# A Mamba block and a routed expert layer: one table set for exp and ln, the first statistics on VectorE, a row sum taken from the residual addition, and small casts in another form

## The chip, the cores and the metric

The kernel runs on one core of a Trainium2 chip. A core has five engines that run their own instruction streams and meet through semaphores: TensorE (PE, matrix products and transposes into the PSUM banks), VectorE (DVE), ScalarE (ACT), GpSimd (POOL) and SyncE (SP, which here only issues DMAs). The metric is the time on the device of one launch, in microseconds.

## The reference

The input x is 8 sequences of 1024 tokens of 512 numbers, in float32. What is computed is, cut to its core:

```python
n  = layernorm(x)
xz = n @ in_proj_w.T;  x_ssm, z = split(xz)
xc = silu(causal_conv4(x_ssm) + conv_b)
B, C, d = split(xc @ x_proj_w.T)            # 16, 16, 1 columns
delta = softplus(d);  A = -exp(A_log)
h[t] = exp(delta[t] * A) * h[t-1] + delta[t] * B[t] * xc[t]
y[t] = h[t] . C[t]
x1 = x + ((y + D * xc) * silu(z)) @ out_proj_w.T
n2 = layernorm(x1)
p  = softmax(n2 @ router_w.T + router_b)     # 8 experts, the best 2 are kept
out = x1 + sum over the best 2 of weight_k * (n2 @ expert_w[k])
```

## The kernel before

The 8192 tokens are cut into 16 blocks of 512. One iteration `j` works on four things at once: the scan of block `j`; what follows the scan for block `j - 1` (`post`: gate, out projection, residual, second norm, router, sorting of the rows by expert); what prepares block `j + 1` (`prep`: first norm, projections, convolution, softplus); and, in groups of two blocks, the expert products of earlier rows and the gathering of their results. Iteration -1 only prepares the first block.

The scan is cut into 16 states times 4 groups of 128 channels, 64 steps. In each, ACT writes the decay exp(delta * A) into a PSUM bank (`decay`, L930), POOL has made `u` = xc times a row of delta * B for two groups at once (L786), and DVE runs the recurrence (L1094). PE transposes the result (L1265), and DVE adds it, weighted by C, into `acc` (L1102). Two or three of the eight banks serve as a ring for the decays.

The order of everything else around these 64 steps is a table of places (`POST`, `PREP`, `EXPERTS` and others): each entry is a place between 0 and 67 in the iteration, and every engine walks the same sorted list and issues what is its own. Each engine works strictly in this order, so an instruction that waits holds back all that stands behind it on its engine. SP walks the list too and issues most DMAs from one queue: the rows of delta * B (`b_ring`), x, the rows for the experts and the stores.

The steps that the change touches:

- `norm_stat` (L944 to L957): for a tile of 128 tokens, ACT sums the row by a Copy with a second result, scales the sum to minus the mean, and sums the squares about it; POOL's `norm_rstd` makes veps, rstd and shift of two tiles (L772 to L776), and ACT applies them (L972).
- `stat2` (L958 to L968): the same for the second norm, on x1. The addition that makes x1, `residual`, is DVE's (L1149).
- `dt_exp` (L1016 to L1023): softplus as abs, exp and ln, three passes of ACT over one tile; DVE's `dt_plus` (L1127) adds max(d, 0), and `b_scale` (L1133) follows. ACT reads its functions from a table set, and a load of a set is put ahead of each function that isn't in the active one.
- `silu_x` (L1007) and `silu_z` (L1011): silu of the convolution and of the gate, on ACT, with decays before and behind.
- `gate_top` (L1159 to L1169), `row_of` (L1192) and `new_group` (L1194 to L1231): DVE on 8 to 128 numbers a partition: the indices of the two best experts are cast and compared with the lanes, the target rows are cast to integers, and every second block a table of expert tiles is made.

Of the kernel before, what the change touches and what calls it, by code (L numbers as in the profile page):

```python
# [5 lines left out]
def mamba_moe_kernel(nc, x, in_w, conv_w, conv_b, xp_w, a_log, d_param, out_w,  # L6
# [17 lines left out]
    E = expert_w.shape[0]  # L24
# [7 lines left out]
    TOP = 2  # L32
# [11 lines left out]
    for i in range(3):  # L44
        g = len(GROUPS) - 3 + i
# [6 lines left out]
    REGION = E * CAP  # L52
# [309 lines left out]
    with ctx:  # L362
        def sb(name, shape, dt=fp32):
            return ctx.enter_context(nc.sbuf_tensor(name, shape, dt))

        def sem(name):
            return ctx.enter_context(nc.semaphore(name))
# [13 lines left out]
        ones = sb("ones", [P, E])  # L381
        lane = sb("lane", [P, E])
        tile_at = sb("tile_at", [P, 2])
# [4 lines left out]
        total = sb("total", [P, Q])  # L388
        spread = sb("spread", [P, Q])
# [23 lines left out]
        x1 = sb("x1", [P, Q, D])  # L413
# [10 lines left out]
        top_lane = sb("top_lane", [P, Q, TOP])  # L424
# [22 lines left out]
        tiles_i = sb("tiles_i", [P, E], i32)  # L447
        tiles_f = sb("tiles_f", [P, E])
# [3 lines left out]
        row_f = sb("row_f", [P, 1])  # L452
        tile_row = [sb(f"tile_row{i}", [P, 1], i32) for i in range(2)]
# [34 lines left out]
        total_ready = sem("total_ready")  # L488
        stat_ready = sem("stat_ready")
# [26 lines left out]
        total2_ready = sem("total2_ready")  # L516
# [30 lines left out]
        GATE_STEPS, WEIGHT_STEPS, TABLE_STEPS = 2 * Q + 2, 15, 14  # L547
# [191 lines left out]
        def _(pool):  # L739
# [5 lines left out]
            nc.gpsimd.memset(minus_one[:], -1.0).then_inc(const_step, 1)  # L745
            nc.gpsimd.memset(mask_before[0][:, 0, :], 0.0).then_inc(const_step, 1)
# [8 lines left out]
            pool.wait_ge(const_step, 11)  # L755
# [6 lines left out]
            pool.wait_ge(const_step, 14)  # L762
# [141 lines left out]
        def _(act):  # L904
# [6 lines left out]
            nc.scalar.dma_start(b_router[:], router_b.rearrange("(a n) -> a n", a=1).to_broadcast([P, E])).then_inc(weights_loaded, 16)  # L911
            act.wait_ge(zeros_ready, 1)
            zeros = x_out[:, 0, :].rearrange("p (a d) -> p a d", a=1)
            squared = [0, 0]

            def steps_of(j, half, pair, steps):
                p, r = j + 1, j - 1
                for s in steps:
# [25 lines left out]
                    elif s[0] == "norm_stat":  # L944
                        q = s[1]
                        if p == 0:
                            act.wait_ge(first_loaded[q], 16)
                        else:
                            act.wait_ge(x_loaded[q % 2], 16 * (2 * (p - 1) + q // 2 + 1))
# [3 lines left out]
                        act.wait_ge(total_ready, p * Q + q + 1)  # L953
# [4 lines left out]
                    elif s[0] == "stat2":  # L958
# [4 lines left out]
                        nc.scalar.activation(square[:], x1[:, q, :], ACT.Copy, accum_out=total2[:, q:q + 1]).then_inc(total2_ready, 1)  # L963
                        act.wait_ge(total2_ready, r * Q + q + 1)
# [37 lines left out]
                    elif s[0] == "silu_x":  # L1002
                        for c in range(C):
                            wait_used(act, j, ("project", c))
                            if c == 0 and half == 0:
                                act.wait_ge(edge_added, j // 2 + 1)
                            nc.scalar.activation(xc[:, 1 - half, c, :], xc[:, 1 - half, c, :], ACT.Silu, bias=b_conv[:, c:c + 1]).then_inc(xc_ready, 1)  # L1007
                    elif s[0] == "silu_z":
                        of = j + s[2]
                        wait_used(act, j, ("z_project", C - 1, s[2]))  # L1010
                        nc.scalar.activation(sz[:, of % 2], sz[:, of % 2], ACT.Silu).then_inc(sz_ready, 1)  # L1011
                    elif s[0] == "xp_evict":
# [62 lines left out]
        def _(dve):  # L1075
            nc.vector.memset(x_out[:, 0, :], 0.0).then_inc(zeros_ready, 1)
            dve.wait_ge(const_step, 14)

            def steps_of(j, half, pair, steps):
                p, r = j + 1, j - 1  # L1080
                for s in steps:
# [14 lines left out]
                    elif s[0] == "h_sum" and s[1] > 0:  # L1096
# [6 lines left out]
                                                       in1=acc[:, q, :], op0=ALU.mult, op1=ALU.add).then_inc(summed, 1)  # L1103
                    elif s[0] == "conv":
# [40 lines left out]
                    elif s[0] == "residual":  # L1145
# [3 lines left out]
                        nc.vector.tensor_tensor(out=x1[:, q, :], in0=ps[:], in1=x1[:, q, :], op=ALU.add).then_inc(free, 1)  # L1149
# [9 lines left out]
                    elif s[0] == "gate_top":  # L1159
                        dve.wait_ge(gate_step, r * GATE_STEPS + 2 * Q)  # L1160
                        wait(dve, mask_ready, r)
                        nc.vector.tensor_copy(top_lane[:], top_at[:, :, 0:TOP]).then_inc(gate_step, 1)  # L1162
                        nc.vector.tensor_tensor(out=below_top[:], in0=top_logit[:], in1=top_logit[:, :, 0:1].to_broadcast([P, Q, 8]),
                                                op=ALU.subtract).then_inc(below_ready, 1)
                        dve.wait_ge(gate_step, r * GATE_STEPS + 2 * Q + 1)
                        first = GROUP_OF[r][1] * Q
                        nc.vector.tensor_tensor(out=pick[:, first:first + Q], in0=lane[:].rearrange("p (q k e) -> p q k e", q=1, k=1).to_broadcast([P, Q, TOP, E]),
                                                in1=top_lane[:].rearrange("p q (k a) -> p q k a", a=1).to_broadcast([P, Q, TOP, E]),
# [5 lines left out]
                    elif s[0] == "row_of":  # L1174
# [17 lines left out]
                        nc.vector.tensor_copy(row_at[:, tiles, :], row_f32[:, tiles, :]).then_inc(rows_ready, 1)  # L1192
                    elif s[0] == "new_group":
                        g = s[1]  # L1194
                        base = g * TABLE_STEPS
                        count = [0]

                        def link(ins):
                            count[0] += 1
                            ins.then_inc(table_step, 1)  # L1200
                            dve.wait_ge(table_step, base + count[0])

                        dve.wait_ge(fill_ready, g + 1)
                        link(nc.vector.tensor_scalar(tiles_i[:], fill[:], -P, None, ALU.bitwise_and))
# [12 lines left out]
                        link(nc.vector.tensor_scalar(past[:, 0, :], tiles_to[:], tile_at[:, 0:1], None, ALU.is_le))  # L1217
# [3 lines left out]
                        link(nc.vector.tensor_scalar(tile_expert[g % 2][:], passed[:, 0:1], float(E - 1), None, ALU.min))  # L1221
                        link(nc.vector.scalar_tensor_tensor(out=row_f[:], in0=passed[:, 0:1], scalar=float(CAP), in1=passed[:, 1:2],
                                                            op0=ALU.mult, op1=ALU.subtract))
                        nc.vector.tensor_scalar(tile_row[g % 2][:], row_f[:], tile_at[:, g % 2:g % 2 + 1], float((g % 2 + 1) * REGION - P),
                                                ALU.add, ALU.min).then_inc(table_step, 1)
# [9 lines left out]
        def _(pe):  # L1235
            pe.wait_ge(const_step, 14)
# [181 lines left out]
```

## Time and profile before

| | |
|---|---|
| median of 3 runs | 2710.67 us (2710.31 to 2716.07) |
| the profiled execution | 2706.66 us, span 2704.8 us |
| busy PE / DVE / ACT / POOL | 84% / 81% / 62% / 66% of the span |
| mean granted TensorE clock | 0.946 of full speed |
| table loads of ACT | 97, 1283 ns each |

The profile is one execution. A row of a group names the line of the kernel, the engine, the operation, what it writes and reads by the program's names (`bank<-ident,h`), shape and count, then its busy time in us and the mean of one in ns, then the idle time of the engine just ahead of it and who ended it. Rows of a timeline give start and duration in us. In the chain of waits each piece is what released the next one, followed back from the end. "Issue" is time in which the engine waited for nothing that the profile shows.

### The profile page before, as it was taken

How to read it: one execution, taken by the hardware profiler on the slowest of the kernel's cores; microseconds unless marked ns; L12 is line 12 of the kernel's file. 1: busy time of each engine (PE TensorE's matmuls, PEld its weight loads, DVE VectorE, ACT ScalarE, POOL GpSimd, SP SyncE). 2: the span in 40 equal slices, each digit the busy share in tenths (PEclk: the TensorE clock that was granted, in tenths of full speed). 3: DMA queues.
4: the chain of work that ended last, by engine and by line, in shares of the span. 5: the costliest groups of instructions: out<-in, count | busy, mean ns of one | idle time of the engine just before them, and what ended most of it. 6: DMA issues, size and time to landing. Idle time of an engine off the chain costs nothing.

```text
span 2704.8 us, 34829 instructions
## 1 busy us (share of the span) xinstructions
PE 2265.1 (84%) x9510; PEld 1308.8 (48%) x9510; DVE 2192.0 (81%) x2888; ACT 1689.7 (62%) x3057; POOL 1792.0 (66%) x1354
## 2 busy tenths in 40 slices
PE   5667777798988888798988889798988889798986
PEld 2435443455545454455545455454545455455432
DVE  1798989899898989899898989989898989878200
ACT  4656575667676686667676676667676676555321
POOL 0556676657576776768686776768686776758351
PEclk9778788899999999999998999999999999999998
DMA  2773421324234454435444444435344353447785
GB/s 92 274 278 110 138 93 43 103 74 133 83 121 116 123 151 111 141 102 160 110 144 123 115 153 110 144 102 168 110 134 136 106 155 106 138 140 195 209 230 144
DMA packets 192572, 366.29 MB, mean 135 GB/s; under 512 B 22912, under 2 KB 22912, under 8 KB 192384
## 3 DMA queue, kind: packets, MB, share of 16 engines
q1 hardware_dynamic: 144272, 263.26, 30.3%
q0 software_dynamic: 28672, 67.13, 11.5%
q10 hardware_dynamic: 19440, 33.69, 3.4%
q8 instruction: 83, 1.36, 0.2%
q14 instruction: 105, 0.86, 0.1%
HBM read 212.73 MB, written 151.26 MB: 135 GB/s over the span
## 4 chain that ended last, share of the span: by engine, by line
PE 32%; DVE 17%; POOL 14%; issue 11%; ACT 5%; DMA 2%; SPq 0%; DVEq 0%; POOLq 0%; ACTq 0%
PE bank L1250 12%; PE bank L1254 11%; PE bank L1265 7%; DVE h L1094 7%; POOL u L786 7%; DVE acc L1102 6%; ACT bank L930 2%; POOL sz L810 2%; DVE xc L1115 2%; PE bank L1245 1%; ACT L930 1%; POOL x_out L884 1%; DVE top_lane L1162 1%; DMA xe<-row_scratch 1%; ACT L1023 1%
## 5 line engine op out<-in xcount | busy, mean ns | idle before, releaser
L786 POOL TENSOR_TENSOR u<-xc,b_ring 128x1024 f32<-128x1024 f32 x512 | 1232.9, 2428 | 605.7 <-DVE h L1094 477.0
L930 ACT ACTIVATE bank<-dt,neg_a 128x512 f32<-128x512 f32 x1024 | 698.0, 687 | 489.3 <-DVE h L1094 434.9
L1265 PE MATMUL bank<-ident,h 128*128 128x128 f32 x4096 | 631.4, 288 | 224.2 <-DVE h L1094 114.4
L1265 PEld LDWEIGHTS bank<-ident,h 128*128 128x128 f32 x4096 | 503.1, 148 | 541.3 <-issue 202.5
L1094 DVE TENSOR_TENSOR_SCAN h<-bank,h_last,u 128x512 f32<-128x512 f32 x512 | 653.4, 1278 | 105.7 <-ACT bank L930 75.2
L1094 DVE TENSOR_TENSOR_SCAN h<-bank,u 128x512 f32<-128x512 f32 x512 | 623.2, 1220 | 110.0 <-ACT bank L930 71.8
L1102 DVE SCALAR_TENSOR_TENSOR acc<-bank,ct,acc 128x512 f32<-128x512 f32 x960 | 699.1, 729 | 6.0 <-PE bank L1265 5.5
L1250 PE MATMUL bank<-w_exp,xeT 128*128 x764 | 375.3, 614 | 51.6 <-ACT xeT L1063 19.2
L1254 PE MATMUL bank<-w_exp,xeT 128*128 x764 | 361.0, 595 | 0.0
L1250 PE MATMUL bank<-xnT,w_in 128*128 128x512 f32 x512 | 257.0, 626 | 21.7 <-DVE acc L1102 19.0
L1254 PE MATMUL bank<-xnT,w_in 128*128 128x512 f32 x512 | 243.3, 598 | 0.0
L1254 PEld LDWEIGHTS bank<-w_exp,xeT 128*128 128x128 f32 x764 | 141.3, 192 | 153.7 <-issue 153.7
L1250 PEld LDWEIGHTS bank<-w_exp,xeT 128*128 128x128 f32 x764 | 133.1, 193 | 169.3 <-issue 168.9
L1115 DVE SCALAR_TENSOR_TENSOR xc<-bank,w_conv,xc 128x511 f32<-128x511 f32 (+2 forms) x192 | 141.1, 741 | 32.2 <-ACT edge L993 31.9
L1070 ACT ACTIVATE ye<-bank 128x512 f32<-128x512 f32 x165 | 96.4, 584 | 101.8 <-PE bank L1254 91.4
L884 POOL DMA_INDIRECT x_out<-result_scratch,rows_of x88 | 143.4, 1630 | 24.8 <-DMA x_out<-result_scratch,rows_of 11.0
L1063 ACT ACTIVATE xeT<-bank 128x512 f32<-128x512 f32 x191 | 110.7, 587 | 77.7 <-PE bank L1265 58.8
L1250 PEld LDWEIGHTS bank<-xnT,w_in 128*128 128x128 f32 x512 | 91.5, 199 | 106.9 <-issue 73.5
L1254 PEld LDWEIGHTS bank<-xnT,w_in 128*128 128x128 f32 x512 | 91.4, 193 | 81.9 <-issue 81.9
L1250 PE MATMUL bank<-w_out,sz 128*128 128x512 f32 x256 | 123.4, 605 | 3.1 <-POOL sz L810 3.1
L1265 PE MATMUL bank<-ident,xe 128*128 128x128 f32 x660 | 104.3, 282 | 24.4 <-DMA xe<-row_scratch 23.7
L1254 PE MATMUL bank<-w_out,sz 128*128 128x512 f32 x256 | 120.4, 592 | 0.0
(156 smaller groups left out, 2305.7 us busy)
## 6 DMA issues: line engine op xcount, KB each, us to landing
b_ring<-b_scratch SPq DMA_DIRECT2D x256, 256.0 KB, 3.7
xe<-row_scratch SPq DMA_DIRECT2D x165, 256.0 KB, 3.0
result_scratch<-ye SPq DMA_DIRECT2D x165, 256.0 KB, 2.8
row_scratch<-x_out ACTq DMA_DIRECT2D x32, 1024.0 KB, 5.6
x<-in_x SPq DMA_DIRECT2D x66, 256.0 KB, 4.6
x_scratch<-x SPq DMA_DIRECT2D x64, 256.0 KB, 2.1
xn<-in_x SPq DMA_DIRECT2D x62, 256.0 KB, 3.2
x_out<-x_scratch SPq DMA_DIRECT2D x44, 256.0 KB, 3.7
```

Source lines behind the costliest of these rows:

```text
L786: nc.gpsimd.tensor_tensor(out=u[:, at:at + 2, :], in0=xc[:, half, 2 * k:2 * k + 2, :], in1=b_ring[:, n % ROWS:n % ROWS + 1, :].to_broadcas ...
L810: nc.gpsimd.tensor_tensor(out=sz[:, 1 - half, c, :], in0=xc[:, 1 - half, c, :], in1=sz[:, 1 - half, c, :], op=ALU.mult).then_inc(y_gated, 1)
L884: nc.gpsimd.indirect_dma_start(x_out[:, q % 2, :], None, res_dram[g % 3][:, :], bass.IndirectOffsetOnAxis(ap=rows_of[g % 3][:, pos * Q + q ...
L930: nc.scalar.activation(decay_bank(j, n, c)[:], dt[:, half, :], ACT.Exp, scale=neg_a[:, c, n:n + 1]).then_inc(decay_ready, 1)
L1063: nc.scalar.activation(xeT[:, tile % 2], ps[:].rearrange("p (k t) -> p k t", k=C), ACT.Copy).then_inc(free, 1)
L1070: nc.scalar.activation(ye_of(tile), ps[:], ACT.Copy).then_inc(free, 1)
L1094: nc.vector.tensor_tensor_scan(out=h[:, n % 2, c, :], data0=decay_bank(j, n, c)[:], data1=u[:, g % UR, :], initial=first, op0=ALU.mult, op ...
L1102: nc.vector.scalar_tensor_tensor(out=acc[:, q, :], in0=hT_bank(k)[:], scalar=ct[:, ip, q, m:m + 1], in1=acc[:, q, :], op0=ALU.mult, op1=AL ...
L1115: nc.vector.scalar_tensor_tensor(out=xc[:, 1 - half, c, away:T], in0=ps[:, 0:T - away], scalar=w_conv[:, c, EDGE - away:TAPS - away], in1= ...
L1250: nc.tensor.matmul(ps, left(k), right(k), start=(k == 0), stop=False)
L1254: last = nc.tensor.matmul(ps, left(k), right(k), start=False, stop=(k == C - 1))
L1265: last = nc.tensor.transpose(ps[:, k * P:(k + 1) * P], tile(k), ident[:])
```

## The change

Four edits; the table of places is the same.

- One table set. ACT loads the set `natural_log_exp_and_others` at the start, `silu_and_others` ahead of each silu step (ahead of its waits) and the first set again behind it. Loads by hand take the place of the automatic ones.
- The first statistics. For the four tiles of block 0, DVE takes mean and variance with bn_stats and bn_aggr and scales them to minus the mean and the sum of squares; ACT skips these steps.
- The second norm's row sums. The residual addition becomes a scalar_tensor_tensor (bank times 1, plus x) with the row sum as second result; ACT's Copy pass over x1 is gone. DVE now waits, ahead of it, for the scaled mean of the same tile of the block before.
- Small casts and operations with a number. The cast of the two best indices is left out, the comparison reads them as integers. The other casts become additions of zeros, and the operations with a number (AND, is_le, min) take a tile of constants as second input.

```diff
@@ norm_stat on ACT
                         if p == 0:
-                            act.wait_ge(first_loaded[q], 16)
-                        else:
-                            act.wait_ge(x_loaded[q % 2], 16 * (2 * (p - 1) + q // 2 + 1))
+                            squared[0] += 1
+                            continue
+                        act.wait_ge(x_loaded[q % 2], 16 * (2 * (p - 1) + q // 2 + 1))
@@ stat2 on ACT
-                        nc.scalar.activation(square[:], x1[:, q, :], ACT.Copy, accum_out=total2[:, q:q + 1]).then_inc(total2_ready, 1)
-                        act.wait_ge(total2_ready, r * Q + q + 1)
                         nc.scalar.activation(mean2[:, q:q + 1], total2[:, q:q + 1], ACT.Copy, scale=-1.0 / D).then_inc(mean2_ready, 1)
@@ silu_x and silu_z on ACT
+                        nc.scalar.preload_act_table_set("silu_and_others")
                         for c in range(C):
...
+                        nc.scalar.preload_act_table_set("natural_log_exp_and_others")
@@ DVE
+                    elif s[0] == "norm_stat" and p == 0:
+                        q = s[1]
+                        dve.wait_ge(first_loaded[q], 16)
+                        nc.vector.bn_stats(out=first_stat[:, q, :], in_=xn_of(p, q)).then_inc(first_half, 1)
+                        dve.wait_ge(first_half, q + 1)
+                        nc.vector.bn_aggr(out=first_mv[:, q, :], in_=first_stat[:, q, :]).then_inc(first_mv_ready, 1)
+                        dve.wait_ge(first_mv_ready, q + 1)
+                        nc.vector.tensor_scalar(mean[:, q:q + 1], first_mv[:, q, 0:1], -1.0, None, ALU.mult).then_inc(mean_ready, 1)
+                        nc.vector.tensor_scalar(spread[:, q:q + 1], first_mv[:, q, 1:2], float(D), None, ALU.mult).then_inc(stat_ready, 1)
@@ residual
-                        nc.vector.tensor_tensor(out=x1[:, q, :], in0=ps[:], in1=x1[:, q, :], op=ALU.add).then_inc(free, 1)
+                        wait(dve, mean2_ready, (r - 1) * Q + q + 1)
+                        nc.vector.scalar_tensor_tensor(out=x1[:, q, :], in0=ps[:], scalar=1.0, in1=x1[:, q, :], op0=ALU.mult, op1=ALU.add,
+                                                       accum_out=total2[:, q:q + 1]).then_inc(free, 1)
@@ gate_top
-                        nc.vector.tensor_copy(top_lane[:], top_at[:, :, 0:TOP]).then_inc(gate_step, 1)
                         nc.vector.tensor_tensor(out=below_top[:], in0=top_logit[:], in1=top_logit[:, :, 0:1].to_broadcast([P, Q, 8]),
                                                 op=ALU.subtract).then_inc(below_ready, 1)
-                        dve.wait_ge(gate_step, r * GATE_STEPS + 2 * Q + 1)
...
-                                                in1=top_lane[:].rearrange("p q (k a) -> p q k a", a=1).to_broadcast([P, Q, TOP, E]),
+                                                in1=top_at[:, :, 0:TOP].rearrange("p q (k a) -> p q k a", a=1).to_broadcast([P, Q, TOP, E]),
@@ new_group (and five more of this kind)
-                        link(nc.vector.tensor_scalar(tiles_i[:], fill[:], -P, None, ALU.bitwise_and))
-                        link(nc.vector.tensor_copy(tiles_f[:], tiles_i[:]))
+                        link(nc.vector.tensor_tensor(out=tiles_i[:], in0=fill[:], in1=whole_tiles[:], op=ALU.bitwise_and))
+                        link(nc.vector.tensor_tensor(out=tiles_f[:], in0=tiles_i[:], in1=mask_before[0][:, 0, :], op=ALU.add))
```

How the order of instructions stands at the places that matter. First ACT at the softplus of one block, before (`dt` is the softplus's input and result, `sp` its working tile, `bank` a PSUM bank):

```order
L1028 ACTIVATE ct<-bank 128x64
L930 ACTIVATE bank<-dt,neg_a 128x512 x2
L1019 ACTIVATE sp<-bank 128x512
L1021 ACTIVATE sp<-sp 128x512
L1023 ACT_TABLE_LOAD
L1023 ACTIVATE sp<-sp 128x512
L930 ACT_TABLE_LOAD
L930 ACTIVATE bank<-dt,neg_a 128x512 x2
```

And the same place after:

```order
L1038 ACTIVATE ct<-bank 128x64
L938 ACTIVATE bank<-dt,neg_a 128x512 x2
L1029 ACTIVATE sp<-bank 128x512
L1031 ACTIVATE sp<-sp 128x512
L1033 ACTIVATE sp<-sp 128x512
L938 ACTIVATE bank<-dt,neg_a 128x512 x2
```

The two loads are gone and nothing else has moved. Next DVE where the two best experts are compared with the lanes (`gate_top`), before:

```order
L1102 SCALAR_TENSOR_TENSOR acc<-bank,ct,acc 128x512
L1162 CAST top_lane<-top_at 128x8
L1163 TENSOR_TENSOR below_top<-top_logit 128x32
L1167 TENSOR_TENSOR pick<-lane,top_lane 128x64
L1094 SCALAR_TENSOR_TENSOR h<-bank,h_last,u 128x512
```

and after:

```order
L1112 SCALAR_TENSOR_TENSOR acc<-bank,ct,acc 128x512
L1183 TENSOR_TENSOR below_top<-top_logit 128x32
L1186 TENSOR_TENSOR pick<-lane,top_at 128x64
L1104 SCALAR_TENSOR_TENSOR h<-bank,h_last,u 128x512
L1112 SCALAR_TENSOR_TENSOR acc<-bank,ct,acc 128x512
```

The cast is gone, and `below_top` stands first in its place. Last the start of DVE's stream, after; before, the MEMSET was followed by the convolution (L1115) at once:

```order
L1086 MEMSET x_out 128x512
L1117 BN_STATS first_stat<-xn 128x6
L1119 BN_AGGR first_mv<-first_stat 128x2
L1121 TENSOR_SCALAR mean<-first_mv 128x1
L1122 TENSOR_SCALAR spread<-first_mv 128x1
L1117 BN_STATS first_stat<-xn 128x6
```

Four such groups of four stand there, one for each tile of block 0, and ACT's stream begins with its table load and the application of the first norm.

## Rows read from the trace of the kernel before

**Rows 1.** The page: busy time of each engine, and the chain that ended last, by engine.
```profile
PE 2265.1 (84%) x9510; PEld 1308.8 (48%) x9510; DVE 2192.0 (81%) x2888; ACT 1689.7 (62%) x3057; POOL 1792.0 (66%) x1354
...
PE 32%; DVE 17%; POOL 14%; issue 11%; ACT 5%; DMA 2%; SPq 0%; DVEq 0%; POOLq 0%; ACTq 0%
```

**Rows 2.** The chain of waits, 1034.5 to 1189 us: start us, us, what.
```profile
1132.68 1.96 PE bank L1250 x4
...
1176.27 0.81 PE bank L1245 x8
```

**Rows 3.** Busy us of each engine in three stretches of that block (first its length).
```profile
1034.50:1048.00 13.50, 11.17 (x43) 5.86 (x42) 13.50 (x20) 5.90 (x12) 7.45 (x13) 1.00 0.19 58
...
1060.50:1077.10 16.60, 14.69 (x59) 7.65 (x58) 14.30 (x17) 11.98 (x20) 14.26 (x8) 1.00 0.57 153
...
1132.70:1176.30 43.60, 43.57 (x187) 25.46 (x187) 36.00 (x48) 31.92 (x67) 30.00 (x22) 1.00 0.48 133
```

**Rows 4.** Groups by line (busy us, mean ns | idle before), and one of DVE's waits.
```profile
L930 ACT ACT_TABLE_LOAD x47 | 60.3, 1283 | 0.8
...
L1162 DVE CAST top_lane<-top_at 128x8 f32<-128x8 uint32 x16 | 29.1, 1816 | 0.0
...
L1204 DVE TENSOR_SCALAR tiles_i<-fill 128x8 int32<-128x8 int32 x9 | 11.1, 1229 | 0.0
...
L1094 DVE TENSOR_TENSOR_SCAN h<-bank,h_last,u 128x512 f32<-128x512 f32 x512 | 653.4, 1278 | 105.7 <-ACT bank L930 75.2 <-PE bank L1265 12.6 <-POOL u L786 8.0
...
DVE dt L1127 <- issue: 16.4, 13, 1.5
```

**Rows 5.** Timeline of ACT and DVE at one softplus: start us, us [idle before].
```profile
1063.71 1.28 ACT L1023 ACT_TABLE_LOAD   x1
...
1065.00 0.63 ACT L1023 ACTIVATE sp<-sp 128x512 f32<-128x512 f32 x1
...
1065.65 1.28 ACT L930 ACT_TABLE_LOAD   x1
...
1065.73 0.69 DVE L1127 SCALAR_TENSOR_TENSOR dt<-bank,sp 128x512 f32<-128x512 f32 x1 [1.31 <-issue]
...
1067.67 1.22 DVE L1094 TENSOR_TENSOR_SCAN h<-bank,u 128x512 f32<-128x512 f32 x1 [0.48 <-ACT bank L930]
```

**Rows 6.** Groups by line: second norm's row sums on ACT, the residual on DVE.
```profile
L963 ACT ACTIVATE square<-x 128x512 f32<-128x512 f32 x64 | 39.7, 621 | 15.8 <-DVE x L1149 14.9
...
L963 ACT ACTIVATION_READ_ACCUMULATOR square<-x 128x1 f32 x64 | 12.1, 188 | 0.0
...
L1149 DVE TENSOR_TENSOR x<-bank,x 128x512 f32<-128x512 f32 x64 | 44.1, 689 | 42.7 <-PE bank L1254 42.6
```

**Rows 7.** Timeline of POOL and DVE in two places of another block.
```profile
861.06 2.52 POOL L786 TENSOR_TENSOR u<-xc,b_ring 128x1024 f32<-128x1024 f32 x1
...
862.51 0.17 DVE L1156 MAX8 top_logit<-logit 128x8 f32<-128x8 f32 x1
...
882.26 2.35 POOL L786 TENSOR_TENSOR u<-xc,b_ring 128x1024 f32<-128x1024 f32 x1 [3.75 <-DVE h L1094]
...
882.74 1.90 DVE L1162 CAST top_lane<-top_at 128x8 f32<-128x8 uint32 x1
```

**Rows 8.** Timeline of the head, and the issue of w_in with us to landing.
```profile
4.71 1.28 ACT L952 ACT_TABLE_LOAD   x1 [4.71 <-DMA xn<-in_x]
...
17.81 0.19 POOL L772 TENSOR_SCALAR veps<-spread 128x2 f32<-128x2 f32 x1 [6.66 <-ACT square L956]
...
19.08 1.52 ACT L972 ACTIVATE x<-x,shift,rstd 128x512 f32<-128x512 f32 x2 [1.36 <-POOL shift L776]
...
22.65 3.75 PE L1250 MATMUL bank<-xnT,w_in 128*128 128x512 f32 x4 [0.73 <-issue]
...
w_in<-in_in_w SPq DMA_DIRECT2D x2, 1024.0 KB, 8.0
```

**Rows 9.** What POOL waited for: us in total, times, longest us.
```profile
POOL u L786 <- DMA b_ring<-b_scratch: 126.8, 21, 46.5
```

More of the change, by code:

```diff
@@ L388, in mamba_moe_kernel @@
         total = sb("total", [P, Q])
+        first_stat = sb("first_stat", [P, Q, 6])
+        first_mv = sb("first_mv", [P, Q, 2])
         spread = sb("spread", [P, Q])
@@ L447, in mamba_moe_kernel @@
         tiles_i = sb("tiles_i", [P, E], i32)
+        whole_tiles = sb("whole_tiles", [P, E], i32)
         tiles_f = sb("tiles_f", [P, E])
@@ L452, in mamba_moe_kernel @@
         row_f = sb("row_f", [P, 1])
+        row_limit = sb("row_limit", [P, 2])
         tile_row = [sb(f"tile_row{i}", [P, 1], i32) for i in range(2)]
@@ L488, in mamba_moe_kernel @@
         total_ready = sem("total_ready")
+        first_half = sem("first_half")
+        first_mv_ready = sem("first_mv_ready")
         stat_ready = sem("stat_ready")
@@ L545, in mamba_moe_kernel @@
         stored = [sem(f"stored{i}") for i in range(2)]
-        GATE_STEPS, WEIGHT_STEPS, TABLE_STEPS = 2 * Q + 2, 15, 14
+        GATE_STEPS, WEIGHT_STEPS, TABLE_STEPS = 2 * Q + 1, 15, 14
         EDGE_STEPS = 5
@@ L745, in _ @@
             nc.gpsimd.memset(minus_one[:], -1.0).then_inc(const_step, 1)
+            for k in range(2):
+                nc.gpsimd.memset(row_limit[:, k:k + 1], float((k + 1) * REGION - P)).then_inc(const_step, 1)
+            nc.gpsimd.memset(whole_tiles[:], -P).then_inc(const_step, 1)
             nc.gpsimd.memset(mask_before[0][:, 0, :], 0.0).then_inc(const_step, 1)
@@ L754, in _ @@
                            allow_small_or_imprecise_dtypes=True).then_inc(const_step, 1)
-            pool.wait_ge(const_step, 11)
+            pool.wait_ge(const_step, 14)
             nc.gpsimd.affine_select(out=ident[:], in_=ident[:], compare_op=ALU.not_equal, fill=1.0, base=0,
@@ L761, in _ @@
                                     pattern=[[0, P]], channel_multiplier=1).then_inc(const_step, 1)
-            pool.wait_ge(const_step, 14)
+            pool.wait_ge(const_step, 17)
             def steps_of(j, half, pair, steps):
@@ L1076, in _ @@
             nc.vector.memset(x_out[:, 0, :], 0.0).then_inc(zeros_ready, 1)
-            dve.wait_ge(const_step, 14)
+            dve.wait_ge(const_step, 17)
             def steps_of(j, half, pair, steps):
@@ L1191, in steps_of @@
                         dve.wait_ge(row_summed, r + 1)
-                        nc.vector.tensor_copy(row_at[:, tiles, :], row_f32[:, tiles, :]).then_inc(rows_ready, 1)
+                        nc.vector.tensor_tensor(out=row_at[:, tiles, :], in0=row_f32[:, tiles, :],
+                                                in1=mask_before[0][:, 0, :].rearrange("p (q k) -> p q k", q=Q), op=ALU.add).then_inc(rows_ready, 1)
                     elif s[0] == "new_group":
@@ L1216, in steps_of @@
                             done_tiles(dve, rows_stored, FIRST_TILE[g - 1])
-                        link(nc.vector.tensor_scalar(past[:, 0, :], tiles_to[:], tile_at[:, 0:1], None, ALU.is_le))
+                        link(nc.vector.scalar_tensor_tensor(out=past[:, 0, :], in0=tiles_to[:], scalar=tile_at[:, 0:1], in1=ones[:, 0:E],
+                                                            op0=ALU.is_le, op1=ALU.mult))
                         link(nc.vector.scalar_tensor_tensor(out=past[:, 1, :], in0=tiles_to[:], scalar=tile_at[:, 0:1], in1=tiles_f[:],
@@ L1220, in steps_of @@
                         link(nc.vector.tensor_reduce(passed[:], past[:], AX.X, ALU.add))
-                        link(nc.vector.tensor_scalar(tile_expert[g % 2][:], passed[:, 0:1], float(E - 1), None, ALU.min))
+                        link(nc.vector.scalar_tensor_tensor(out=tile_expert[g % 2][:], in0=passed[:, 0:1], scalar=float(E - 1), in1=ones[:, 0:1],
+                                                            op0=ALU.min, op1=ALU.mult))
                         link(nc.vector.scalar_tensor_tensor(out=row_f[:], in0=passed[:, 0:1], scalar=float(CAP), in1=passed[:, 1:2],
                                                             op0=ALU.mult, op1=ALU.subtract))
-                        nc.vector.tensor_scalar(tile_row[g % 2][:], row_f[:], tile_at[:, g % 2:g % 2 + 1], float((g % 2 + 1) * REGION - P),
-                                                ALU.add, ALU.min).then_inc(table_step, 1)
+                        nc.vector.scalar_tensor_tensor(out=tile_row[g % 2][:], in0=row_f[:], scalar=tile_at[:, g % 2:g % 2 + 1],
+                                                       in1=row_limit[:, g % 2:g % 2 + 1], op0=ALU.add, op1=ALU.min).then_inc(table_step, 1)
                         dve.wait_ge(table_step, base + TABLE_STEPS)
@@ L1235, in _ @@
         def _(pe):
-            pe.wait_ge(const_step, 14)
+            pe.wait_ge(const_step, 17)
             def take(j, key):
```

7 lines of the change are left out of this document (4 added, 3 removed).

## The prediction, made before the changed kernel was run

> **What bounds the kernel now.** I read the page first [rows 1]: no engine fills the span (PE 84%, DVE 81%), and the chain of waits is PE for 32%, DVE 17%, POOL 14%, ACT 5%. So the work is a loop that changes hands, and the question is who holds it where. The token blocks repeat every 150 to 155 us. I took one of them (1034.5 to 1189.0 us), followed the chain of waits through it, and then asked for each engine's busy time between the points where the chain changes engine. The chain starts in DVE's scans, runs through POOL's gate weights, through ACT's softplus and back to DVE. From 1132.7 to 1176.3 us, 43.6 us long, every piece of it is a PE piece; two of them are shown [rows 2]. In that stretch PE is busy 43.57 of 43.60 us, while DVE, ACT and POOL have 7.6, 11.7 and 13.6 us to spare; between 1034.5 and 1048.0 it is DVE that is full and PE that has 2.3 us to spare; between 1060.5 and 1077.1 both wait for each other and PE has 1.9 us to spare [rows 3]. So the same microsecond taken off ACT or DVE is worth everything or nothing, depending on the stretch.
>
> **The change, part by part.**
>
> *Table sets.* ACT loads 97 tables before (47 of them ahead of decays [rows 4]); the order of the changed kernel has 65, one at the start and four a block. The load between exp and ln of the softplus is gone, and the one behind ln. The two around each silu stay. So 32 x 1.28 = 41 us leave ACT. What that is worth is read at one softplus [rows 5]. The first load (1063.71) stands ahead of ln; DVE's L1127, which needs ln, idled 1.31 us and started at 1065.73. (The idle time is called "issue", but it ends 0.1 us after ln does.) The second load (1065.65) stands ahead of the next decay, for which the scan at 1067.67 waited 0.48 us. ACT gets 2.57 us earlier there, but DVE has work of its own between, so DVE gains 1.31 + 0.48 = 1.79 us. L1127's waits of this kind are 16.4 us in 13 places [rows 4]; with 13 x 0.48 = 6.2 us behind them, 22.6 us. Late next is PE: it has 1.9 us of idle time in the stretch for the 1.79 us asked [rows 3], and it works in a fixed order. I take 80%, 18 us; the bounds are 0 and 22.6. Ahead of the first block both loads lie alone on the path: 2.6 us more.
>
> By the Trainium skill (ScalarE: Activation LUTs, "What ACT_TABLE_LOAD costs") a switch takes 1283 ns and then some 1380 ns of drain. The trace agrees with the first and shows nothing of the second: ln begins at 1065.00, 0.01 us after a load of 1.28 us that began at 1063.71, and ends at 1065.63, 0.02 us ahead of the next [rows 5]. With the drain, ACT would get another 2.8 us at each softplus, and DVE could use none of it.
>
> *Row sums of the second norm.* ACT loses a pass of 621 ns and its accumulator read of 188 ns, 64 times [rows 6], 52 us. All of these stand in the stretch that PE fills, so I count 0. If PE were not what ends there, at most 4 x 0.81 = 3.2 us a block could come back, 48 us in 15 blocks; that is the other end. DVE pays for it: the addition of 689 ns [rows 6] becomes a form with a second result, which must be read out; bounded below by that addition with ACT's 188 ns behind it (+0.19 us, 0.8 us a block), above by a scan's 1278 ns with the same (+0.78 us, 3.1 us a block) [rows 4, 6]. DVE has 7.6 us to spare in this stretch [rows 3], so either costs 0 there; without that cover it would be 12 to 50 us over 64 additions. I take the lower price, since reading a bank and a tensor is what the addition does already. The new wait, on the mean2 of one block earlier, is some 150 us old when it is asked; behind it stand DVE's scans, and they never see it.
>
> The Trainium skill (Vector Engine (DVE) Microarchitecture Reference, "Points that are easy to get wrong") warns that such a form with two SBUF sources that aren't bf16 runs at half speed. Here one source is a PSUM bank, so by the rule it shouldn't; even if it did, the price would lie inside the bounds above.
>
> *No small casts.* The cast L1162 takes 1816 ns in the mean and the AND at L1204 1229 ns [rows 4], both for 8 numbers a partition. The timeline says why: POOL's u runs from 882.26 to 884.61, the cast starts at 882.74 and ends at 884.64 [rows 7]. It is held until u ends. 15 of 16 casts are held so, 15 x 1.73 = 26 us above the 0.17 us of a small instruction, and the ANDs cost 9 x 1.06 = 9.5 us above it: 35 us, all in stretches that DVE fills, with PE room of 2.3 us [rows 3]. Does the hold go with the cast? What stands in its place now is a tensor_tensor (below_top, then pick), and in place of the AND by a number a tensor_tensor too, each with both inputs in SBUF. A MAX8 with one input in SBUF passed in 0.17 us at 862.51, under a u that ran from 861.06 to 863.58 [rows 7]. No row shows an instruction with two SBUF inputs under a u. So the value lies between 35 us and nothing but the 0.1 us by which the old cast kept pick waiting behind u's end (15 x 0.1 = 1.5 us). MAX8 and the cast both read one small SBUF tensor, and only one is held: it is the way of reading that decides, and an instruction with two SBUF inputs has to read a second stream. I take the lower end, 1.5 us, and know that it is the least certain term.
>
> The Trainium skill (SBUF — State Buffer, "SBUF: two separate sides") has a rule on this: a VectorE instruction in a two-port mode, or with two SBUF inputs against a GpSimd operation that reads SBUF, needs a port pair that only one of them can have, and the other waits. The held cast agrees with it, and the MAX8 as well. By the rule the new forms give nothing; by a reading in which only casts are held they give the 35 us.
>
> *First statistics on DVE.* ACT does the first four tiles one after the other, from their landing at 4.71 us on; POOL's second veps follows at 17.81, the second pair is applied at 19.08 and the first projection starts at 22.65 [rows 8]. DVE is idle all that time. bn_stats isn't in the trace; its price lies between the 689 ns of an addition over 512 columns and a scan's 1278 ns [rows 4, 6], and three small ones of 0.17 us with their gaps come behind it: 1.3 us a tile, at worst 1.9. That gives the two veps at 7.4 and 10.0. From veps to apply it is 1.3 us, from apply through transposes and evictions to the next step 3.5 to 3.6 us (17.81 to 19.08 to 22.65). So ACT applies the first pair at 8.7, is free for the second at 12.2 instead of 19.08, and the projection starts at 15.8. w_in is issued twice in the first 4 us and lands 8.0 us later [rows 8], so it is there. Gain 6.8 us, at worst 5; it needs no cover.
>
> **Sum** against the profiled execution (2706.66 us, span 2704.8): 18 + 2.6 + 0 + 1.5 + 6.8 = 29 us. The median of the runs shown is 2710.67, 4 us above that execution; 29 us off the median give **2682 us**. By the bounds of these terms alone it lies between 2665 and 2700.
>
> **The rivals.**
> - *The new forms pass under u.* For it: MAX8 passes. Against: they read two streams. It gives 35 us more, nine tenths of it through PE's room of 2.3 us: 2682 - 32 = 2650.
> - *PE takes the softplus gain.* For it: PE is the fullest engine and has only 1.9 us there. Against: in that very stretch the chain runs through ACT and DVE. 18 us fall away: 2700.
> - *Slower: the b rows come late.* POOL's u has waited 126.8 us for b_ring's transfers, 46.5 us of it once, at the start [rows 9]. These loads stand in SP's single queue behind others. If the new pace shifts them so that each of 256 comes 0.25 us later, 64 us are added: 2682 + 64 = 2746; from 0.12 us a load on the kernel is slower than before. Against: these waits are only 21, and the scans change their pace by 1 to 2%.
>
> **How the numbers follow.** Forecast 0.48, new forms pass 0.34, PE takes it 0.12, slower rival 0.06. The range is 2638 to 2700: its upper end is the third case, its lower end the second with the whole 35 us and some of the statistics' 48. Anything under 0.2% (5.4 us) can't be told from no change. Faster 0.89 (the first two cases and most of the third, which still has 11 us); same 0.05; slower 0.06.
>
> **What would show it.** 65 table loads; the dt addition without its 1.3 us wait; an accumulator read behind each residual, DVE dearer by 12 us or more there, and PE still full over 43 us. The instruction in the cast's place decides the largest term: 1.8 us for below_top is my forecast, 0.18 us the first rival, and likewise for the AND. The first projection near 16 us. I am wrong if u's waits for b_ring grow, if the stretch that PE fills gets shorter (then ACT's passes did count), or if exp in its new table set doesn't take the 0.69 us of before.

## The result and the profile of the changed kernel

The changed kernel takes 2679.55 us in the median of 4 runs (2678.04 to 2685.2), the kernel before 2710.49 us in the same rounds (4 runs, 2708.05 to 2716.07). The ratio is 0.9887 with a 95% interval of 0.9866 to 0.9908: 31 us faster, between 25 and 36. The forecast was 2682 us, 29 us faster. The profiled execution took 2679.27 us, its span is 2676.8 us, and the mean granted TensorE clock was 0.942 of full speed, against 0.946 before.

The page gives the busy times, as in [rows 1]:

```profile
PE 2268.0 (85%) x9510; PEld 1312.7 (49%) x9510; DVE 2189.0 (82%) x2952; ACT 1597.3 (60%) x2877; POOL 1792.5 (67%) x1357
...
PE 33%; POOL 21%; DVE 18%; issue 15%; ACT 4%; DMA 3%; SPq 0%; DVEq 0%; POOLq 0%; ACTq 0%
```

ACT lost 92 us of work and the kernel 31 us. DVE's busy time is the same to 3 us, and that is the first thing to see: the casts are gone, and their 29 us are not. The groups by line that the change touches (busy us, mean ns | idle before); the loads of L1015 and L1018 read like those of L1009:

```profile
L1183 DVE TENSOR_TENSOR below_top<-top_logit 128x32 f32<-128x32 f32 x16 | 29.0, 1814 | 0.0
...
L1224 DVE TENSOR_TENSOR tiles_i<-fill,whole_tiles 128x8 int32<-128x8 int32 x9 | 7.5, 835 | 0.0
...
L1146 DVE SCALAR_TENSOR_TENSOR dt<-bank,sp 128x512 f32<-128x512 f32 x16 | 11.0, 690 | 11.4 <-ACT sp L1033 11.1
...
L1169 DVE SCALAR_TENSOR_TENSOR x<-bank,x 128x512 f32<-128x512 f32 x64 | 44.1, 688 | 58.4 <-PE bank L1276 58.3
...
L1169 DVE DVE_READ_ACCUMULATOR x<-bank,x 128x1 f32 x64 | 5.3, 83 | 0.0
...
L1009 ACT ACT_TABLE_LOAD x16 | 20.5, 1283 | 0.3
...
L1021 ACT ACT_TABLE_LOAD x16 | 20.5, 1283 | 0.3
L919 ACT ACT_TABLE_LOAD x1 | 1.3, 1283 | 4.5 <-issue 4.5
```

Against [rows 4] and [rows 6]: the cast of 1816 ns is gone, and `below_top`, which now stands in its place, takes 1814 ns. There are 65 table loads, four times 16 and one. The addition behind the softplus has lost its "issue" wait of 16.4 us; what is left is the 11.1 us of the first block. The residual addition takes 688 ns as before, and the read of its second result 83 ns.

The timeline of one gate shows the first point best (start us, us, then the instruction; POOL and DVE, other rows left out):

```profile
1014.38 2.35 POOL L793 TENSOR_TENSOR u<-xc,b_ring 128x1024 f32<-128x1024 f32 x1 [3.62 <-DVE h L1104]
...
1014.86 1.92 DVE L1183 TENSOR_TENSOR below_top<-top_logit 128x32 f32<-128x32 f32 x1
```

POOL's `u` ends at 1016.73 and `below_top` at 1016.78: it is held as the cast was in [rows 7]. The two do not meet by chance: the row of `u` names DVE's scan as what it waited for (`<-DVE h L1104`), and that is the scan right ahead of `below_top`, with one addition between them. DVE itself starts the `u` that holds it, 0.5 us ahead of the held instruction in 15 of the 16 blocks, before the change and after. Then the stretch in which PE was full, as in [rows 3] (its length, then busy us of PE, PEld, DVE, ACT and POOL, the clock, the DMA share and GB/s):

```profile
1112.60:1156.20 43.60, 43.45 (x186) 25.37 (x186) 35.99 (x52) 29.40 (x60) 30.04 (x22) 1.00 0.49 133
```

PE is busy for all of it, and ACT works 2.5 us less in it for nothing. That the stretch has kept its length is seen in the chain of waits, which is PE's from 1112.72 to 1157.12 here, 44.4 us, and from 1132.68 to 1177.08 in the kernel before [rows 2]:

```profile
1112.72 1.96 PE bank L1272 x4
...
1156.31 0.81 PE bank L1267 x8
```

The head, as in [rows 8]:

```profile
3.89 0.69 DVE L1117 BATCH_NORM_STATS2 first_stat<-xn 128x6 f32<-128x512 f32 x1 [2.49 <-DMA xn<-in_x]
...
4.53 1.28 ACT L919 ACT_TABLE_LOAD   x1 [4.53 <-issue]
...
4.97 0.68 DVE L1117 BATCH_NORM_STATS2 first_stat<-xn 128x6 f32<-128x512 f32 x1
...
6.29 0.19 POOL L779 TENSOR_SCALAR veps<-spread 128x2 f32<-128x2 f32 x1 [3.39 <-DVE spread L1122]
...
7.66 1.52 ACT L978 ACTIVATE xn<-xn,shift,rstd 128x512 f32<-128x512 f32 x2 [1.85 <-POOL shift L783]
8.36 0.19 POOL L779 TENSOR_SCALAR veps<-spread 128x2 f32<-128x2 f32 x1 [0.80 <-DVE spread L1122]
...
14.64 3.75 PE L1272 MATMUL bank<-xnT,w_in 128*128 128x512 f32 x4 [0.73 <-issue]
```

The first projection starts 8.0 us earlier. POOL's wait for the rows of delta * B, the slower rival's sign [rows 9], has hardly moved:

```profile
POOL u L793 <- DMA b_ring<-b_scratch: 131.3, 22, 44.1
```

Something else has grown: POOL's share of the chain is 21% for 14%, and DVE's scans wait 37.1 us for `u` where they waited 26.4. Faster ACT and DVE come earlier to POOL's door too; how much of the gain stays there was not tested.

### The profile page after: what moved, and what is told of

Its sections match the earlier page's. It is cut to its first block, busy times and chain, and to the rows that moved or that the text cites. A ratio compares the mean times of both kernels' runs of the same rounds, so it can differ in the third digit from the quotient of the medians.

```text
span 2676.8 us, 34714 instructions
## 1 busy us (share of the span) xinstructions
PE 2268.0 (85%) x9510; PEld 1312.7 (49%) x9510; DVE 2189.0 (82%) x2952; ACT 1597.3 (60%) x2877; POOL 1792.5 (67%) x1357
## 4 chain that ended last, share of the span: by engine, by line
PE 33%; POOL 21%; DVE 18%; issue 15%; ACT 4%; DMA 3%; SPq 0%; DVEq 0%; POOLq 0%; ACTq 0%
PE bank L1272 12%; POOL u L793 12%; PE bank L1276 11%; DVE h L1104 8%; PE bank L1287 7%; DVE acc L1112 7%; DVE xc L1134 2%; POOL sz L817 2%; POOL x_out L891 2%; ACT bank L938 2%; PE bank L1267 1%; POOL row_scratch L878 1%; DMA xe<-row_scratch 1%; DMA result_scratch<-ye 1%; PE bank L1349 1%
## 5 line engine op out<-in xcount | busy, mean ns | idle before, releaser
L1104 DVE TENSOR_TENSOR_SCAN h<-bank,h_last,u 128x512 f32<-128x512 f32 x512 | 652.7, 1276 | 102.1 <-ACT bank L938 64.2
L1104 DVE TENSOR_TENSOR_SCAN h<-bank,u 128x512 f32<-128x512 f32 x512 | 621.6, 1216 | 104.3 <-ACT bank L938 61.0
```

Source lines behind the costliest of these rows:

```text
L1104: nc.vector.tensor_tensor_scan(out=h[:, n % 2, c, :], data0=decay_bank(j, n, c)[:], data1=u[:, g % UR, :], initial=first, op0=ALU.mult, op ...
```

## The experiments

Each kernel but the probe, which ran once, was timed in five rounds beside the kernel before, and the ratio to it is given with its 95% interval; 0.1% is 2.7 us. The first four make one part of the change each.

**The table set alone.** The hunks on ACT's `preload_act_table_set`, and nothing else.

> The kernel before with the table set alone (ACT's exp and ln from one set, softplus without its own two loads). Theory of the prediction: 18 us in the blocks and 2.6 us at the head, so 20 to 21 us under the kernel before, about 2690 us; 65 table loads against 96 or so. Rival 1 (the matmuls on PE take the gain, since little room is left beside them): 2 to 5 us only, about 2707 us. Rival 2 (the gain in the blocks came from another part of the change): the same 2 to 5 us.

Measured: 2687.19 us, ratio 0.9905 (0.9889 to 0.992), 26 us faster, between 22 and 30. Both rivals fall; but it is 5 us more than the prediction's 20.6, which called for the two experiments on the loads below.

**The first statistics alone.** The hunks on `norm_stat` for block 0.

> The kernel before with the first statistics alone moved to VectorE. Theory: the first projection starts 7 to 8 us earlier, and all of that stays to the end: 2702 to 2704 us. Rival: the weights' transfers or the first softplus are what the first scan waits for, and under 3 us stays.

Measured: 2704.17 us, ratio 0.9962 (0.9949 to 0.9976), 7 to 14 us faster. The rival falls. The start of the first scan is another gauge, for the head alone. First the kernel before, then this one, then the one with the table set alone, then the whole change:

```profile
67.97 4.64 DVE L1094 TENSOR_TENSOR_SCAN h<-bank,u 128x512 f32<-128x512 f32 x4 [9.73 <-POOL u L786]
```
```profile
60.95 4.64 DVE L1098 TENSOR_TENSOR_SCAN h<-bank,u 128x512 f32<-128x512 f32 x4 [9.92 <-POOL u L790]
```
```profile
64.02 4.64 DVE L1099 TENSOR_TENSOR_SCAN h<-bank,u 128x512 f32<-128x512 f32 x4 [9.96 <-POOL u L786]
```
```profile
56.18 4.64 DVE L1104 TENSOR_TENSOR_SCAN h<-bank,u 128x512 f32<-128x512 f32 x4 [9.71 <-POOL u L793]
```

The statistics give 7.0 us up to here, the table set 4.0, both together 11.8. This gauge has a spread as well: in four executions whose kernels have neither the statistics nor the table set of the change (the kernel before, the row sums alone, the casts alone, and the kernel before with `gate_top` later) the first scan starts at 67.97, 68.58, 66.33 and 66.87 us, 2.3 us apart.

**The row sums alone.** The hunks on `stat2` and `residual`.

> The kernel before with the second norm's row sums alone taken from the residual addition. Theory: the stretch is filled by PE, so the 64 passes that leave ACT are worth nothing: within 3 us of the kernel before. Rival 1: ACT's pass was late there, and up to 48 us go. Rival 2: VectorE's second instruction (83 ns in the changed kernel, 64 times, 5.3 us) falls on the path: 5 us slower.

Measured: 2712.73 us, ratio 1.0001 (0.9992 to 1.001). Nothing, to within 3 us, although ACT is rid of 52 us of work; both rivals fall. The table of waits says where the work went (DVE: us in total, times, longest). Before:

```profile
DVE h L1094 <- ACT bank L930: 147.0, 148, 5.2
DVE x L1149 <- PE bank L1254: 42.6, 32, 7.1
```

With the row sums on DVE:

```profile
DVE h L1091 <- ACT bank L929: 129.1, 131, 5.2
DVE x L1147 <- PE bank L1253: 58.8, 32, 7.0
```

The scans wait 17.9 us less for ACT's decays, and the residual additions wait 16.2 us more for the out projection. The loss of one wait is the gain of the other: in the stretch that PE fills, DVE only comes earlier to the same door.

**The casts alone.** The rest of the hunks.

> The kernel before with the small casts alone taken out. Theory: the instruction that follows the cast is held instead under POOL's u (1.8 us), and what goes is a count of short instructions: 1 to 2 us, at most 5. Rival: the hold goes with the cast, 25 to 35 us faster, about 2680 us.

Measured: 2711.91 us, ratio 0.9991 (0.9981 to 1.0002), between 5 us faster and no change. `below_top` is held for 1.8 us here too:

```profile
L1166 DVE TENSOR_TENSOR below_top<-top_logit 128x32 f32<-128x32 f32 x16 | 29.0, 1815 | 0.0
```

So the four parts give 26, 10, 0 and 2 us by their ratios, 38 in sum, where the whole gives 31. The intervals are 2 to 4 us on either side for each part and 6 us for the whole, so this difference of 7 us is not clear of the noise.

**The softplus loads put back.** On top of the table set alone:

```diff
+nc.scalar.preload_act_table_set("natural_log_exp_and_others")
 nc.scalar.activation(sp[:], sp[:], ACT.Ln, bias=1.0).then_inc(sp_step, 1)
+nc.scalar.preload_act_table_set("natural_log_exp_and_others")
```

> The kernel with the table set alone (2687 us), and in every softplus a load of the same set put back ahead of ln and behind it, by hand: 32 loads of 1.28 us more. Theory (the softplus loads are what the table set gained, 18 to 22 us in the blocks and 2.6 at the head): 2705 to 2711 us, near the kernel before. Rival (a part came from silu's load, which no longer waits behind the convolution): clearly under the kernel before, by 4 to 6 us or more.

Measured: 2704.78 us, ratio 0.9979 (0.9968 to 0.999). Of the 26 us, 20 are the softplus loads' (0.9979 less 0.9905), and 6 stay with this kernel, between 3 and 9. The 20 carry some 5 us on either side, an estimate from the two intervals. The wait of `dt` that the prediction counted is back, 15.8 us in 13 places for the 16.4 of [rows 4]:

```profile
DVE dt L1134 <- issue: 15.8, 13, 1.4
```

The median lies just under the theory's range, and the rival is right: a second thing was in the edit.

**Silu's load behind its wait again.** On top of the table set alone, `silu_and_others` is loaded behind the waits of the first silu of the convolution, not ahead of them, and likewise behind the wait of the gate's silu.

> The kernel with the table set alone (2687 us), but silu's set is loaded behind the waits of the first silu, as before the change, instead of ahead of them. Theory: in most blocks ACT had waited for VectorE's convolution ahead of this load, so up to 16 x 1.28 us come back on the path of xc and of the softplus behind it; 3 to 6 us slower than 2687. Rival: the load is covered either way, no difference.

Measured: 2692.66 us, ratio 0.9928 (0.9916 to 0.9941): 6 us slower than the table set alone, as much as was left over. In the kernel before, the automatic load stood behind the wait for the convolution:

```profile
743.22 1.28 ACT L1007 ACT_TABLE_LOAD   x1 [0.55 <-DVE xc L1122]
744.52 2.56 ACT L1007 ACTIVATE xc<-xc,b_conv 128x512 f32<-128x512 f32 x4
```

By hand, ahead of the wait, it follows the last decay at once, and the wait runs under it (the kernel with the table set alone):

```profile
732.41 0.68 ACT L931 ACTIVATE bank<-dt,neg_a 128x512 f32<-128x512 f32 x1
733.11 1.28 ACT L1004 ACT_TABLE_LOAD   x1
734.40 2.56 ACT L1009 ACTIVATE xc<-xc,b_conv 128x512 f32<-128x512 f32 x4
```

The size can be worked out too. ACT's idle time ahead of this load, over all blocks, first in the kernel before and then with the table set alone:

```profile
L1007 ACT ACT_TABLE_LOAD x16 | 20.5, 1283 | 12.4 <-DVE xc L1122 12.2
```
```profile
L1004 ACT ACT_TABLE_LOAD x16 | 20.5, 1283 | 0.3
```

The 12.2 us are eight waits: 4.23 and 4.72 us in two early blocks, and 0.54 or 0.55 us in six later ones. A load of 1.28 us placed ahead of them can cover 1.28 us of each long one and all of each short one, 2 x 1.28 + 6 x 0.55 = 5.9 us. The load ahead of the gate's silu has 0.3 us of idle time ahead of it in either place and gives nothing.

**Which forms are held.** A kernel of its own: POOL starts a long instruction, and DVE issues a small one 0.14 us behind it.

> No part of the layer is computed (x is copied to the output). POOL starts an instruction over 128x1024 float32 (kind 0: two SBUF inputs; kind 1: one SBUF input; kind 2: a small memset only) and VectorE issues one small form right behind its start, 3 times each: cast, copy, tensor_scalar, tensor_tensor and scalar_tensor_tensor with two SBUF inputs, both with one PSUM input, MAX8, tensor_reduce, AND with a tile and with a number, and a sum and a copy of 128x512. Theory (two SBUF inputs need the port that POOL's instruction holds): both forms with two SBUF inputs and both casts are held over 1.5 us, MAX8, tensor_reduce and the forms with a PSUM input take under 0.3 us; integers as floats. Rival (only conversions and integers are held): tensor_tensor in float32 takes 0.2 us.

Measured: a form's time by itself, behind POOL's instruction with two inputs (2.34 us), and behind POOL's with one (2.77 us). The copy, as an example of the held ones, then MAX8 of the others:

```profile
8.80 2.34 POOL L67 TENSOR_TENSOR big_c<-big_a,big_b 128x1024 f32<-128x1024 f32 x1
8.94 2.23 DVE L32 COPY copy_out<-src 128x32 f32<-128x32 f32 x1 [0.26 <-POOL tick_in L65]
...
11.33 2.77 POOL L69 TENSOR_SCALAR big_c<-big_a 128x1024 f32<-128x1024 f32 x1
11.46 0.94 DVE L32 COPY copy_out<-src 128x32 f32<-128x32 f32 x1 [0.28 <-POOL tick_in L65]
...
14.42 0.18 DVE L32 COPY copy_out<-src 128x32 f32<-128x32 f32 x1 [2.03 <-POOL tick_in L65]
...
20.79 2.24 DVE L34 TENSOR_TENSOR two_out<-src 128x32 f32<-128x32 f32 x1 [0.26 <-POOL tick_in L65]
...
44.54 2.34 POOL L67 TENSOR_TENSOR big_c<-big_a,big_b 128x1024 f32<-128x1024 f32 x1
44.68 0.20 DVE L38 MAX8 max_out<-src 128x8 f32<-128x32 f32 x1 [0.26 <-POOL tick_in L65]
...
62.88 2.22 DVE L41 TENSOR_SCALAR andn_out<-src_i 128x8 int32<-128x8 int32 x1 [0.26 <-POOL tick_in L65]
```

The cast, the copy, the operations with a number (multiply and AND), and every form with two SBUF inputs were held until POOL's instruction with two inputs ended. MAX8, tensor_reduce and both forms with a PSUM input took 0.19 to 0.20 us at any time. This is the theory; the rival (only conversions and integers) falls with the plain float32 copy. By the Trainium skill (SBUF — State Buffer, "SBUF: two separate sides"), a VectorE instruction in a two-port mode or with two SBUF inputs must have a port pair that a GpSimd operation may hold, while it reads SBUF. The probe agrees with it in which forms are held; of the forms with one input it shows that they are held, not in which mode they ran. The change swapped held forms for other held forms. A sum and a copy of 128x512 were held in the same way: 2.74 and 2.48 us, for 0.69 and 0.43 by themselves.

**The gate one place later.** On the changed kernel, one number:

```diff
-        "gate_top": [31.83],
+        "gate_top": [32.83],
```

> The changed kernel with one number of the table of places changed: gate_top from 31.83 to 32.83, so that below_top and pick come behind one more scan and addition of VectorE, when POOL's u has ended. Theory (an instruction with two SBUF inputs is held until u ends, and the time lies in a stretch that VectorE fills): below_top takes 0.19 instead of 1.9 us in 15 places, 26 us leave VectorE and 20 to 25 reach the end: about 2657 us. Rival (PE or ACT is what ends there, as for the casts): less than 5 us, 2675 to 2680 us.

Measured: 2658.78 us, ratio 0.9806 (0.9793 to 0.9819), 21 us under the changed kernel and 52 under the kernel before. One more scan and addition now stand ahead of `below_top`, and `u` ends within 0.1 us of its start:

```profile
1005.03 2.36 POOL L793 TENSOR_TENSOR u<-xc,b_ring 128x1024 f32<-128x1024 f32 x1 [3.62 <-DVE h L1104]
...
1007.29 0.18 DVE L1183 TENSOR_TENSOR below_top<-top_logit 128x32 f32<-128x32 f32 x1
```

`below_top` takes 0.18 or 0.19 us in all 16 places, so 26 us of holding are gone, and 21 or 22 of them reach the end, with 7 us on either side, an estimate from the two intervals. The prediction's rival had put it at nine tenths, which is not excluded.

**The same number on the kernel before.**

> The kernel before, with all its casts, and only gate_top's place changed from 31.83 to 32.83. Theory (what costs is the place under POOL's u, and not the cast): the cast takes 0.17 instead of 1.8 us, and the kernel gains what the same move gained on the changed kernel, 20 us: about 2690 us. Rival (a cast is held for a reason of its own): the cast still takes over 1 us and under 5 us are gained.

Measured: 2683.39 us, ratio 0.9888 (0.9873 to 0.9903), 26 to 34 us faster, more than the 20 of the theory. The cast takes 160 ns at its new place:

```profile
L1162 DVE CAST top_lane<-top_at 128x8 f32<-128x8 uint32 x16 | 2.6, 160 | 0.0
```

One number in a table thus gives as much as the four edits together. What holds the cast is its place under `u`, and not that it is a cast. DVE's busy time falls by 27.4 us here and by 24.7 us with the same move on the changed kernel. The gain differs from the 21 us there by about what the two intervals allow, and that difference was not followed up.

**`new_group` later as well.** `gate_top` at 32.83, and `new_group` at 7 for 6.

> The changed kernel with gate_top at 32.83 and new_group one place later too (7 for 6). With the first move alone it took 2659 us, and the AND tiles_i was still held for 6.5 us over 7 places. Theory: at most these 6.5 us leave VectorE, but the next scan waits for ACT there, so 0 to 3 us are gained: 2656 to 2659. Rival: new_group now falls on POOL's next u and costs 5 us or more: 2664.

Measured: 2671.06 us, ratio 0.9853 (0.9838 to 0.9868), 12 us slower than with the first number alone. The rival is right. In the first version of these lines `new_group` stands at 6, in the second at 7:

```profile
L1224 DVE TENSOR_TENSOR tiles_i<-fill,whole_tiles 128x8 int32<-128x8 int32 x9 | 7.9, 878 | 0.0
...
L1225 DVE TENSOR_TENSOR tiles_f<-tiles_i,mask_before 128x8 f32<-128x8 int32 x9 | 1.5, 166 | 0.3
```
```profile
L1224 DVE TENSOR_TENSOR tiles_i<-fill,whole_tiles 128x8 int32<-128x8 int32 x9 | 3.6, 399 | 0.0
...
L1225 DVE TENSOR_TENSOR tiles_f<-tiles_i,mask_before 128x8 f32<-128x8 int32 x9 | 16.6, 1848 | 0.3
```

At 6 the chain's first instruction is held for 0.56 to 2.08 us in seven places, until a `u` that is already running ends, and the rest runs in the gap behind it. At 7 the second one catches the next `u` from its start, 2.26 to 2.37 us in seven places. Together the two cost 10.8 us more, which is nearly all of the 12.

**The gate later, row sums on ACT again.**

> The changed kernel with gate_top at 32.83 (2659 us) and the second norm's row sums back on ACT as before the change. Theory (the stretch of the residual is filled by PE at this pace too): within 3 us of 2659. Rival 1: ACT's passes count now that VectorE is faster, 5 us or more slower. Rival 2: the second result's read (64 x 83 ns) had been on the path: up to 5 us faster.

Measured: 2657.49 us, ratio 0.9798 (0.9784 to 0.9811), against 0.9806 with the sums on DVE: no difference. At this pace too the row sums are worth nothing. Either of the two is the fastest kernel found, 2% under the kernel before.

## Why the prediction came out, and where it did not

**Table sets, predicted 18 + 2.6, measured 26.** The softplus loads gave 20 us, close to the 20.6 of the sum. How much of this lies at the first softplus (2.6 in the sum) and how much in the blocks is not separated: with the loads put back the first scan starts 1.1 us later, which is inside that gauge's spread. What failed is the step by which the two loads around each silu stay and so count nothing. They stay in number, but the one ahead moved past a wait, which is worth 6 us. The order of instructions shows no waits, so comparing the two orders could not tell it; what tells it is the place of the `preload` line ahead of `wait_used`, with the 12.2 us of ACT's waits there. The rival by which PE takes the gain has fallen: with 1.9 us of room for 1.79 us asked, PE followed. The decays take 687 ns in the new set as in the old.

**Row sums, predicted 0, measured 0 (within 3 us).** The reason held: the stretch is still full of PE, and the wait moved from ACT to PE. The price on DVE was mis-sized: "dearer by 12 us or more" was built on ACT's 188 ns for reading an accumulator; DVE's read takes 83 ns, 5.3 us in all. It did not matter, as PE's stretch covers it. For the same reason nothing hangs on the remark that half speed would lie inside the bounds, which its own numbers don't bear out: 689 ns doubled, with 188 behind it, are 1566 ns, and the upper bound is 1278 + 188 = 1466.

**Casts, predicted 1.5, measured 2 (0 to 5).** The forecast for `below_top` was 1.8 us, and it took 1.814. The reason given, that an instruction with two SBUF inputs reads a second stream, was an argument when it was made, with chances of 0.48 and 0.34; the probe bears it out. The AND came out in part: `tiles_i` is held in 7 of 9 places as before, but takes 7.5 us in all for 11.1. How much of a `u` is left when the instruction arrives differs from block to block, in the kernel before as well (0.57 to 2.09 us where it is held).

**First statistics, predicted 6.8, measured 6.5 at the first projection and 7.0 at the first scan** (7 to 14 by the ratio). The number is right partly by luck. Two errors stood in this step. The data do not land at 4.71 us: DVE starts on them at 3.89. What ended at 4.7 was ACT's own issue of its seven weight DMAs: its early load, which waits for no data, starts no sooner than 4.53, with the cause "issue". In the kernel before, the last of the seven ran from 3.88 to 4.62:

```profile
3.88 0.74 ACTq L911 DMA_DIRECT2D b_router<-in_router_b  x1
```

And a tile takes DVE 1.08 us (3.89 to 4.97), not 1.3. Both errors made POOL's steps 1.1 and 1.6 us later in the forecast than they came (6.29 and 8.36 us). A third thing was left out and goes the other way: without the early table load ACT still has to load its set, 1.28 us, behind POOL's `shift` and ahead of the first application. With the statistics alone it starts at 9.14 and the projection at 16.12, with the whole change at 7.66 and 14.64. The forecast was 15.8, 0.3 us early for the one and 1.2 us late for the other. The rows with the statistics alone:

```profile
9.14 1.52 ACT L976 ACTIVATE xn<-xn,shift,rstd 128x512 f32<-128x512 f32 x2
...
16.12 3.75 PE L1263 MATMUL bank<-xnT,w_in 128*128 128x512 f32 x4 [0.73 <-issue]
```

**Slower: late b rows.** No sign of it: 131.3 us of waiting for 126.8, and 125 to 136 us in the other kernels.

**The sum.** 29 us for 31 is closer than the working deserves. The sum leaves out 6 us in the table set; with them it would be 35 us, within the interval of 25 to 36 but no longer within 2 us of the median. Measured one by one the parts come to 38 us, and the intervals are too wide to say whether parts hide each other or the difference is chance. The bounds of 2665 and 2700 are not both those of the terms: with each term at its lesser end (0, 2.6, 0, 1.5 and 5) the gain is 9 us, about 2702, but with each at its greater end (22.6, 2.6, 48, 35 and 6.8) it is 115 us, about 2596, and with the row sums and the casts as forecast it is 33.5 us, 2677. The prediction gives no sum for 2665.

## What to carry to other kernels

An instruction that takes ten times as long as others of its size may be held by something, as here; look at what runs beside it and at when it ends, and move it by a place before rewriting it. Rewriting it helps only if the new form reads in another way: here a form with one of its inputs in PSUM, a MAX8 and a reduction passed, and a copy, a cast, an operation with a number or two SBUF inputs did not. Work taken from an engine inside a stretch that another fills showed up here as a longer wait for that other engine, and was worth nothing; and where loads are placed by hand, their place relative to the waits is an edit of its own.

## What was not expected of the hardware

- Behind POOL's instruction with one SBUF input (2.77 us) the held forms were let go early: the small ones took 0.92 to 0.95 us, not 2.6, and the sum and the copy of 128x512 took 1.45 and 1.18 us, each 0.75 us above its time alone. Why, no run shows. Behind the one with two inputs (2.34 us) they took 2.2 us, its whole length. The Trainium skill (SBUF — State Buffer, "SBUF: two separate sides") has the port pair held for the whole instruction; for the form with one input this probe shows otherwise, and the measurement decides.
- A second result on DVE is cheap: 83 ns for the read, and nothing on the addition itself (688 ns for 689).
- A load of the set that is already active costs the same 1.28 us, as the softplus loads put back show.
